# Gathers of the sorted rows tied to the second products of the last dense block

## The chip, the cores and the metric

The kernel runs on one core of one Trainium2 chip. The metric is device time in microseconds (us) of one execution; the median of a few executions is compared. A profiled execution has a span (first to last instruction of the program) and, a little longer, a time of its own.

## What is computed

The input is x, 8 batches of 256 tokens with 128 features (2048 tokens). Two blocks follow each other, each a conditioning part and a layer of 8 experts with 512 hidden units. What matters here is the expert layer of the second block, which picks two experts for each token:

```
w, idx = top_k(softmax(xn @ gate_w), 2)
cw = weights of the two chosen experts, normalised
h = gelu(xn @ w1[e] + b1[e])
out_e = h @ w2[e] + b2[e]
output = sum over e of cw[e] * out_e, plus the residual
```

## The kernel before, in words

The 2048 tokens are four groups of 512. Of the second expert layer, groups 0 to 2 are computed **sorted**: each of their 12 blocks of 128 tokens is scattered twice (once for each chosen expert) into a table in DRAM, `scx`; 19 tiles of 256 sorted rows go through their expert; each tile's result is stored into `scy` in DRAM; and 24 indirect gathers (block i, choice k; number n = 2i + k) fetch the result rows back into `yg`, 128 rows of 128 floats each. Group 3 is computed **densely**, all 8 experts on all its 512 tokens.

Every expert layer is a row of units that run over TensorE (PE), ScalarE (ACT) and VectorE (DVE). A unit is a first product (`pe_m1`: 128 hidden units), a gelu, for a split unit a high part (ACT) and a low part (`lo_part`, L725, DVE), and a second product (`pe_m2`), which lies on PE's queue 4.2 units later. The units are numbered: first the dense units of the first layer (US = 128 of them), then two for each sorted tile, to UD = 166, then the 32 dense units of group 3. In this text dense unit n means number UD + n, n = 0 to 31. In group 3 even units are full precision (their second product is the two matmuls of L667) and odd units are split (three matmuls, L678 to L680; low part on DVE). First products of odd and even units are the three matmuls of L616 to L618.

Each second product adds one to the semaphore `s_m2` when it is complete, so `s_m2 >= UD + n + 1` means that dense unit n's second product is complete. The first product of unit u waits, through `bank_read`, until unit u - 4 has left its PSUM bank: for an odd unit that is its low part on DVE.

The order of the work is fixed by numbers: `at(queue, position, function)` puts a piece of work on an engine's queue, each queue is sorted by position once, and the engine then runs it in that order, waiting on semaphores. The position unit is one computing unit. On POOL the 24 gathers are the last 24 entries. On DVE, `weigh(i)` (L1905 and L1908) waits for both gathers of block i and forms the weighted sum of the two rows; on PE, `moe(i)` transposes that (L1918) 2.2 positions later. After four blocks, `add_moe` (L804) adds the transposed result to the output of a group, and SP stores the group (`store`, L1966). DVE's queue also holds, between these, for each dense expert `gated` (L772) and an addition (L794).

Counted from UD, the order on DVE at the end is: weigh 8 (22.6), gated (23.5) with its addition, add_moe of group 1 (23.95), weigh 9 (24.3), low part 23 (24.4), weigh 10 (26.0), low part 25 (26.4), gated (27.5) with its addition, weigh 11 (27.7), low part 27 (28.4), low part 29 (30.4), add_moe of group 2 (30.75), and the rest of group 3. PE runs, at the same count, first product 27, second product 23 (27.2), first product 28, second product 24 (28.2), transpose 10 (28.2), first product 29, second product 25 (29.2), transpose 11 (29.9), first product 30.

Of the kernel before, what the change touches and what calls it, by code (L numbers as in the profile page):

```python
# [127 lines left out]
def build_adaln_ffn(nc, t, out):  # L128
    STEPS = step_order()
    NS0 = 32  # L130
    US = 4 * NS0
    UD = US + 2 * NTL
# [17 lines left out]
    with ExitStack() as ctx:  # L150
# [3 lines left out]
        def sem(name):  # L154
            return ctx.enter_context(nc.semaphore(name))
# [151 lines left out]
        s_m2 = sem("s_m2")  # L307
# [1578 lines left out]
        def gather(i, k):  # L1886
            n = 2 * i + k

            def fn(pool):
                if n == 0:  # L1890
                    for z in range(NY):
                        pool.wait_ge(t_ys[z], 16 * ((NTL + NY - 1 - z) // NY))
                    pool.wait_ge(t_pl, 1)
                    pool.wait_ge(s_m2, US)
                pool.indirect_dma_start(yg[:, n, :], None, scy, bass.IndirectOffsetOnAxis(idx2[:, k, i:i + 1], 0))\  # L1895
                    .then_inc(t_yg[i], 16)
            return fn
# [199 lines left out]
```

## Time and profile before

| what | us |
|---|---|
| median of 3 runs | 356.56 |
| lowest and highest of them | 355.7, 357.98 |
| profiled execution, its own time | 356.69 |
| its span | 354.9 |
| granted TensorE clock in it | 0.995 |

The profile lists instructions by engine with start, duration and the idle time before them. For a DMA the duration is the time on the issuing engine; the landing of its data is given apart, counted from the issue's start. A wait for several semaphores is put down to the one that came last by the profile.

### The profile page before, as it was taken

What the parts mean: (1) busy time and instruction counts of PE and PEld (TensorE: products, weight loads), DVE (VectorE), ACT (ScalarE), POOL (GpSimd) and SP (SyncE); (2) the same over time, 40 slices, a digit from 0 to 9 for tenths busy, and PEclk for the clock granted to TensorE, in tenths of its full rate; (3) what the DMA queues carried; (4) which work ended last, traced back from release to release, by engine and by line L of the source; (5) the groups of instructions that cost most, each with busy time, mean ns of one, the idle gap of its engine ahead of it and who ended that gap; (6) DMA issues with size and microseconds to landing.
All of it is one profiled execution on the core that took longest, in us unless ns stands there. A gap on an engine that the chain in (4) does not pass through costs nothing. (4 is left out here: it accounts for less than half of the span.)

```text
span 354.9 us, 7112 instructions
## 1 busy us (share of the span) xinstructions
PE 339.5 (96%) x2105; PEld 195.5 (55%) x2106; DVE 241.4 (68%) x728; ACT 238.3 (67%) x424; POOL 166.3 (47%) x167
## 2 busy tenths in 40 slices
PE   8889999999999999999989989989998999998994
PEld 5566653444444445455454445437897998543441
DVE  0355637877755676988888668347699897365774
ACT  1585566777777775767867747747687888765661
POOL 5499998200002764626866856810023500177720
PEclk9999999999999999999999999989999999999999
DMA  7649932520007656325553300131243322552321
GB/s 210 214 105 416 400 126 74 162 81 2 0 8 197 154 143 151 70 89 102 178 142 115 78 21 24 41 89 32 77 127 110 111 64 71 136 144 83 83 52 59
DMA packets 47232, 40.27 MB, mean 113 GB/s; under 512 B 7011, under 2 KB 41427, under 8 KB 47067
## 3 DMA queue, kind: packets, MB, share of 16 engines
q1 hardware_dynamic: 44600, 35.99, 35.2%
q0 software_dynamic: 1568, 3.18, 3.3%
q10 hardware_dynamic: 1026, 0.65, 0.6%
q8 instruction: 18, 0.29, 0.3%
q14 instruction: 20, 0.16, 0.1%
HBM read 28.14 MB, written 11.67 MB: 112 GB/s over the span
## 5 line engine op out<-in xcount | busy, mean ns | idle before, releaser
L725 DVE SCALAR_TENSOR_TENSOR l<-bank,h 128x512 f16<-128x512 f32 x118 | 80.3, 683 | 20.3 <-ACT h L713 18.1
L701 ACT ACTIVATE bank<-bank,b1f 128x512 f32<-128x512 f32 x80 | 52.9, 661 | 57.0 <-PE bank L618 56.9
L667 PE MATMUL bank<-h,w 128*128 128x512 f32 x160 | 82.6, 598 | 0.0
L794 POOL TENSOR_TENSOR acc<-acc,tmp 128x512 f32<-128x512 f32 x32 | 42.4, 1325 | 70.5 <-DVE tmp L772 58.7
L713 ACT ACTIVATE h<-bank 128x512 f16<-128x512 f32 x108 | 64.2, 595 | 3.7 <-PE bank L657 1.2
L701 ACT ACTIVATE h<-bank,b1f 128x512 f32<-128x512 f32 x80 | 54.9, 687 | 6.4 <-PE bank L618 5.4
L616 PE MATMUL bank<-xh,whl 128*128 128x512 f16 x128 | 48.6, 380 | 0.9 <-DVE l L725 0.6
L617 PE MATMUL bank<-xl,whl 128*128 128x512 f16 x128 | 48.6, 379 | 0.0
L618 PE MATMUL bank<-xh,whl 128*128 128x512 f16 x128 | 48.6, 379 | 0.0
L694 ACT ACTIVATE bank<-bank,b1f 128x256 f32<-128x256 f32 x76 | 30.8, 443 | 15.5 <-PE bank L595 13.3
L1895 POOL DMA_INDIRECT whl<-sorted_out,idx x24 | 23.2, 967 | 31.5 <-PE bank L667 24.4
L667 PEld LDWEIGHTS bank<-h,w 128*128 128x128 f32 x160 | 30.5, 192 | 11.1
L772 DVE SCALAR_TENSOR_TENSOR tmp<-bank,b2T,Gs 128x512 f32<-128x512 f32 x28 | 20.9, 746 | 15.0 <-PE bank L680 15.0
L1813 POOL DMA_INDIRECT sorted_in<-xs,idx x24 | 27.0, 1125 | 8.7 <-issue 6.3
L655 PE MATMUL bank<-first,h 128*128 x152 | 27.6, 220 | 0.0
L656 PE MATMUL bank<-first,h 128*128 x152 | 27.5, 220 | 0.0
L657 PE MATMUL bank<-first,l 128*128 x152 | 27.5, 219 | 0.0
L616 PEld LDWEIGHTS bank<-xh,whl 128*128 128x128 f16 x128 | 12.9, 101 | 23.7 <-DVE l L725 9.3
L680 PE MATMUL bank<-l,w 128*128 128x512 f16 x64 | 24.3, 379 | 0.0
L679 PE MATMUL bank<-h,w 128*128 128x512 f16 x64 | 24.3, 379 | 0.0
L678 PE MATMUL bank<-h,w 128*128 128x512 f16 x64 | 24.2, 379 | 0.0
L617 PEld LDWEIGHTS bank<-xl,whl 128*128 128x128 f16 x128 | 12.5, 98 | 20.1 <-issue 14.5
(220 smaller groups left out, 657.1 us busy)
## 6 DMA issues: line engine op xcount, KB each, us to landing
Gs<-gates SPq DMA_DIRECT2D x40, 256.0 KB, 5.0
wraw<-in_w SPq DMA_DIRECT2D x16, 512.0 KB, 4.0
sorted_in<-zer SPq DMA_DIRECT2D x14, 448.0 KB, 6.1
wraw<-sorted_in SPq DMA_DIRECT2D x19, 128.0 KB, 2.2
sorted_out<-yo SPq DMA_DIRECT2D x19, 128.0 KB, 1.8
first<-in_xtm SPq DMA_DIRECT2D x1, 1024.0 KB, 8.4
mg<-in_gbc SPq DMA_DIRECT2D x8, 128.0 KB
w<-in_w SPq DMA_DIRECT2D x8, 128.0 KB, 2.3
```

What stands on the lines that cost most here:

```text
L616: pe.matmul(o[:, :], w_h, a, start=True, stop=False)
L617: pe.matmul(o[:, :], w_h, b_, start=False, stop=False)
L618: pe.matmul(o[:, :], w_l, a, start=False, stop=True).then_inc(s_m1, 1)
L655: pe.matmul(oo, a, w_h, start=(c == 0 and k == 0 and z == 0), stop=False, skip_group_check=True)
L656: pe.matmul(oo, a, w_l, start=False, stop=False, skip_group_check=True)
L657: last = pe.matmul(oo, b_, w_h, start=False, stop=(c == 1 and k == 1), skip_group_check=True)
L667: pe.matmul(o[:, :], w2[:, e, j * 128:j * 128 + 128], h32[:, nfull[u] % NH, :], start=(c == 0), stop=(c == 3))\
L694: last = act.activation(bank[u % 4][:, k * TS:k * TS + TS], bank[u % 4][:, k * TS:k * TS + TS], ACT.Gelu, bias=b1f[1][:, 2 * c + k:2 * c + ...
L701: act.activation(o, bank[u % 4][:, :], ACT.Gelu if layer else ACT.Gelu_apprx_tanh, bias=b1f[layer][:, e * 4 + c:e * 4 + c + 1], scale=1.0 ...
L713: eng.activation(dst, bank[u % 4][:, :], ACT.Copy, scale=HS).then_inc(s_hia, 1)
L725: dve.scalar_tensor_tensor(l16[:, slot(u), :], bank[u % 4][:, :], HS, h16[:, slot(u), :], ALU.mult, ALU.subtract).then_inc(s_lo, 1)
L794: eng.tensor_tensor(a, a, tmp[:, i % NTMP, :], ALU.add).then_inc(s_acc, 1)
```

## The change

The single wait `s_m2 >= US`, which only the first gather has (it protects memory that `yg` shares with weights of the first layer), is replaced. Every gather n now waits until dense unit n's second product is complete. The other waits of the first gather stay. Since the last dense units are numbers 24 to 31, gather 23 waits for dense unit 23.

```
                     pool.wait_ge(t_pl, 1)
-                    pool.wait_ge(s_m2, US)
+                pool.wait_ge(s_m2, UD + n + 1)
                 pool.indirect_dma_start(yg[:, n, :], None, scy, ...
```

## Rows read from the trace of the kernel before

**Rows 1.** The page, busy time, share of the span and instructions of each engine.

```profile
PE 339.5 (96%) x2105; PEld 195.5 (55%) x2106; DVE 241.4 (68%) x728; ACT 238.3 (67%) x424; POOL 166.3 (47%) x167
```

**Rows 2.** The chain that ended last, around 318 to 326: start us, us, what.

```profile
318.04 5.67 DMA whl<-sorted_out,idx
...
323.81 0.30 DVE mo L1905
...
324.41 0.69 DVE l L725
...
325.23 0.38 PE bank L616
```

**Rows 3.** Timeline of POOL: gathers 12, 13 and 23 of the 24.

```profile
324.29 1.01 POOL L1895 DMA_INDIRECT whl<-sorted_out,idx  x1 [0.31 <-issue]
325.61 0.94 POOL L1895 DMA_INDIRECT whl<-sorted_out,idx  x1 [0.30 <-issue]
...
338.32 0.94 POOL L1895 DMA_INDIRECT whl<-sorted_out,idx  x1 [0.31 <-issue]
```

**Rows 4.** Timeline of PE, the last 35 us: start us, us, line, operation.

```profile
322.51 1.02 PE L667 MATMUL bank<-h,w 128*128 128x512 f32 x2
...
326.31 0.38 PE L680 MATMUL bank<-l,first 128*128 128x512 f16 x1
...
335.20 0.38 PE L680 MATMUL bank<-l,first 128*128 128x512 f16 x1
...
338.12 0.38 PE L680 MATMUL bank<-l,first 128*128 128x512 f16 x1
...
339.94 0.38 PE L616 MATMUL bank<-xbh,first 128*128 128x512 f16 x1
...
341.02 0.38 PE L680 MATMUL bank<-l,first 128*128 128x512 f16 x1
...
342.86 0.38 PE L616 MATMUL bank<-xbh,first 128*128 128x512 f16 x1
...
344.15 0.27 PE L1918 MATMUL bank<-ident,mo 128*128 128x128 f32 x1
```

**Rows 5.** Timeline of POOL around two scatters that wait (189 and 217).

```profile
189.73 1.03 POOL L1813 DMA_INDIRECT sorted_in<-xs,idx  x1 [2.36 <-DVE idx L1721]
...
217.08 1.09 POOL L1813 DMA_INDIRECT sorted_in<-xs,idx  x1 [0.17 <-issue]
```

**Rows 6.** Timeline of DVE, the instruction that released the scatter at 189.73.

```profile
189.22 0.22 DVE L1721 TENSOR_REDUCE idx<-oh 128x8 uint32<-128x64 f32 x1
```

**Rows 7.** L1895's landings; gathers starting in 333.2:336.9, 328.1:330, 338.3:339, 331.9:332.1.

```profile
DMA to landing us min/median/max: 2.5/2.5/2.6
...
DMA to landing us min/median/max: 3.5/3.8/4.0
...
DMA to landing us min/median/max: 3.3/3.3/3.3
...
DMA to landing us min/median/max: 3.4/3.4/3.4
```

**Rows 8.** Timeline of SP's queue, the store of group 1.

```profile
338.04 0.35 SPq L1966 DMA_DIRECT2D out_T<-acc  x1
```

**Rows 9.** Timeline of DVE, weigh 10 to weigh 11.

```profile
339.17 0.27 DVE L1905 TENSOR_SCALAR mo<-whl,wA 128x128 f32<-128x128 f32 x1
339.47 0.35 DVE L1908 SCALAR_TENSOR_TENSOR mo<-whl,wA,mo 128x128 f32<-128x128 f32 x1
339.74 0.68 DVE L725 SCALAR_TENSOR_TENSOR l<-bank,h 128x512 f16<-128x512 f32 x1
341.54 0.75 DVE L772 SCALAR_TENSOR_TENSOR tmp<-bank,b2T,Gs 128x512 f32<-128x512 f32 x1 [1.12 <-PE bank L680]
342.33 0.69 DVE L794 TENSOR_TENSOR acc<-acc,tmp 128x512 f32<-128x512 f32 x1
...
342.94 0.28 DVE L1905 TENSOR_SCALAR mo<-whl,wA 128x128 f32<-128x128 f32 x1
343.25 0.35 DVE L1908 SCALAR_TENSOR_TENSOR mo<-whl,wA,mo 128x128 f32<-128x128 f32 x1
```

## Prediction before the change was run

> **What bounds the kernel now.** I read the page first: PE is busy for 96% of the span [rows 1], so the end is set by PE's queue, and a change on POOL costs time only where it makes PE wait, or where it delays what follows PE's last product. Next I read the chain of waits, to see whether the gathers ever stand on the path. They do once: a gather that started at 318.04 took 5.67 us to land, weigh 3 waited for it on DVE, a low part was queued behind weigh 3, and PE's first product at 325.23 waited for that low part [rows 2]. The reader should see the order of things there: gather, weigh, low part, first product. That is how a late gather reaches PE. Weighing and low parts share DVE's queue, in a fixed order. The chain also gives the small delays between them: from landing to weigh 318.04 + 5.67 = 323.71 to 323.81, so 0.10; from the end of a low part (324.41 + 0.69 = 325.10) to PE at 325.23, so 0.13 [rows 2]. Last I read the timelines of POOL, PE and DVE over the last 35 us, to set each gather's start beside the second product that it will have to wait for.
>
> **The wait removed.** `s_m2 >= US` was met when the first layer ended, long before the gathers. The first gather waits in fact for the last stores of sorted rows. The page puts that wait down to a matmul, because `s_m2` keeps counting. Removing it is worth nothing, and the new wait of gather 0 names a product that is complete before those stores have landed.
>
> **Gathers 0 to 12: no change.** Gather 12 starts at 324.29 [rows 3]; dense unit 12's second product ends at 322.51 + 1.02 = 323.53 [rows 4]. Add the time that POOL takes from a release to the start of an indirect DMA: the scatter at 189.73 was released by the DVE instruction that ended at 189.22 + 0.22 = 189.44, so 0.29 [rows 5, 6]. 323.82 is before 324.29, so gather 12 still starts when POOL comes to it, and the earlier ones have more room. An extra wait that is already met adds little: the scatter at 217.08 has waits of its own and stands 0.17 behind the work before it, less than the 0.30 between plain gathers [rows 3, 5]. From both sides, then, 0 to 0.3 for the whole first half; I take 0.
>
> **Gathers 13 to 23: delayed.** Unit 13's product ends at 326.31 + 0.38 = 326.69 [rows 4], so gather 13 starts at 326.98 in place of 325.61 [rows 3]. From there on gathers go at PE's pace and not at POOL's, and the gap grows: unit 23's product ends at 341.02 + 0.38 = 341.40, so gather 23 starts at 341.69 in place of 338.32, 3.4 us later [rows 3, 4]. Nothing else is queued behind gathers on POOL; each waiting gather holds only later gathers. Who waits for them is DVE (weigh), and behind weigh on DVE the low parts, and behind those PE.
>
> How long does a gather take to land? Three with no other transfer of note took 2.5 to 2.6; two near the first output store took 3.5 and 4.0; the one that began 0.28 after the store of group 1 took 3.3; and one with no store around took 3.4 [rows 7, 8].
>
> **Where the delay meets PE.** Three places are tight, all with the same sum.
>
> Gather 19, weigh 9, low part 23, first product 27. Unit 19 ends at 335.20 + 0.38 = 335.58 [rows 4]. Add 0.29 (POOL), 2.5 (landing), 0.10 (DVE starts), 0.57 from weigh to low part (339.17 to 339.74 [rows 9]), 0.68 for the low part [rows 9] and 0.13 (PE): 339.85. First product 27 starts at 339.94 [rows 4]. It fits with 0.09 to spare: no cost.
>
> Gather 21, weigh 10, low part 25, first product 29. Unit 21 ends at 338.12 + 0.38 = 338.50, so gather 21 starts at 338.79, 0.75 after the store of group 1 was issued at 338.04 [rows 4, 8]. I take 3.3, the row nearest to it, between 2.5 and 4.0 [rows 7]. It lands at 342.09, weigh 10 starts at 342.19, the low part ends at 342.19 + 0.57 + 0.68 = 343.44, PE goes on at 343.57. First product 29 now starts at 342.86 [rows 4], so PE stands for 0.71.
>
> Gather 23, weigh 11, transpose 11. Undisturbed (no store is near it): 341.69 + 2.5 + 0.10 = 344.29 for weigh 11, which takes 343.25 + 0.35 - 342.94 = 0.66 [rows 9], and 0.13 to PE: 345.08 against 344.15 now [rows 4], which is 0.93. But weigh 11 is also behind DVE's own queue: after the late low part 25 (343.44) come gated and its addition (341.54 to 342.94 when they run back to back, 1.40 [rows 9]), so weigh 11 starts at 344.84, ends at 345.50, and the transpose starts at 345.63. That is 1.48 later than now, of which 0.71 was lost already at first product 29 and 0.77 is new.
>
> What comes after transpose 11 on PE (first product 30, second products 26 to 31) runs without a gap worth naming, and the last gated, addition and store follow the last product. No gather is left to wait for and nothing catches up, so the end moves by the whole 1.48.
>
> Bounds of this sum. Low: gather 21 lands in 2.5; then weigh 10 starts at 341.39, PE's first product 29 is free at 342.77 and isn't held, weigh 11 waits for gather 23 alone, and 0.93 is left; with POOL released as quickly as PE (0.13 in place of 0.29), 0.77. High: gather 21 takes 4.0, 0.7 more: 2.18. The nearest row to gather 21 is the 3.3 one, so I keep 1.5.
>
> The gather's landing time is the term that counts most at transpose 11, and the rows give 2.5 for it undisturbed [rows 7]. The Trainium skill ("DMA: Bandwidth & Descriptors", Anatomy of one DMA) fits a DMA issued from GpSimd with 2.0 us plus its bytes over 436 GB/s, which for a gather of 64 KB is an estimate of 2.15. By that, the undisturbed end would be 0.35 less, 0.6 late in place of 0.93. The rows disagree with it, and they decide.
>
> **The sum.** The profiled execution took 356.69, 0.13 over the median of 356.56. With 1.5 added to the median: 358.0.
>
> **The rivals.**
>
> No change that can be seen: the gathers are late but the cover holds. For it speaks that a gather now lands well ahead of its weigh, that the order leaves 2.75 us (341.40 to 344.15 [rows 4]) between the product and the transpose, and that fewer gathers are in flight together. Against it speaks that the steps between them add up to 3.68. For it to hold, landing would have to take under 1.6 us; none does [rows 7]. That most gathers' waits are met anyway (13 of 24) is the way in which the change would not do what it says. At most a few tenths would be seen: 356.6 to 356.9.
>
> Slower by more than 1%: the three tight places are hit one after the other. If gather 19 takes 3.4, as one did with no store near [rows 7], first product 27 starts 0.9 - 0.09 = 0.81 late; PE's later products, which release gathers 20 to 23, then move by 0.81 as well, and the 1.48 comes on top: 2.3. If gather 23 also takes 4.0 in place of 2.5 [rows 7], weigh 11 waits for it and some 0.9 more is lost (344.29 + 1.5 = 345.79 against 344.84): 3.2, and with a landing of 5.67 as in [rows 2] it would be 4.9. The mechanism is a loop: PE late, gather late, weigh late, PE later still. It passes 1% (3.6 us) when gather 19 lands about 1 us late and gather 23 some 2 us late; I price it in the middle of 3.2 and 4.9, at 4, which is 360.5.
>
> Faster: the stall that is there now would have to go, the PE wait behind the gather at 318.04. Without it PE would have come to 325.23 earlier by 1 to 1.5 us, and if the tail were covered too: 355.3. Against it, that gather isn't moved: its wait is met by then, as worked out above.
>
> **How the numbers follow.** The forecast (358.0; own range 356.9 to 359.2, which is 0.77 to 2.18 with about half a microsecond for the median of a few runs) gets 0.62. No visible change gets 0.20, slower by more than 1% 0.14, faster 0.04. Executions of before lie between 355.7 and 357.98, so that differences under 1% (3.6 us) can hardly be told from none. The range goes down to 356.3, which takes in most of the no-change case, and up to 360.2, which takes in the start of the slower one. The classes: faster by over 1% has 0.02 (even the faster rival is only 0.4% faster), slower by over 1% has 0.14, within 1% has 0.84.
>
> **What would show each step.** Gather 12 should start as now (about 324.3) and gather 13 some 1.4 later; from there gathers should lie 1.3 to 1.7 apart in place of 1.25, each about 0.3 after its second product, with POOL's idle time put down to matmuls of L667 and L680. DVE's wait for gathers at L1905 should be longer than now and lie at weigh 8 to 11, and PE should show idle time before first product 29 (released by L725) and before transpose 11 (released by L1908), 1.5 us in sum, and none before first product 27. After transpose 11 the distance to the end should be as now. I would be wrong if a wait on POOL cost time even when met (gathers before number 13 move), if the release to the gather took much more than 0.29, or if landings in the tail, which I read from gathers in a denser stream, came out otherwise.

## The result, and the profile after

The changed kernel takes 358.07 us (median of 20 runs, 356.19 to 359.92) against 356.6 (20 runs, 354.64 to 357.98): 1.0043 times as long, 95% interval 1.0028 to 1.0059, which is 1.0 to 2.1 us more. The forecast was 358.0.

The page has the same shape as before: PE is busy for nearly the whole span, which is 357.0 us here.

```profile
PE 340.8 (95%) x2105; PEld 197.0 (55%) x2106; DVE 240.6 (67%) x728; ACT 238.2 (67%) x424; POOL 166.6 (47%) x167
```

The gathers, timeline of POOL in the changed kernel (numbers 12, 13, 21 and 23). They answer to [rows 3].

```profile
325.28 0.95 POOL L1895 DMA_INDIRECT whl<-sorted_out,idx  x1 [0.30 <-issue]
327.88 0.94 POOL L1895 DMA_INDIRECT whl<-sorted_out,idx  x1 [1.66 <-PE bank L680]
...
339.69 0.94 POOL L1895 DMA_INDIRECT whl<-sorted_out,idx  x1 [0.45 <-PE bank L680]
...
342.63 0.94 POOL L1895 DMA_INDIRECT whl<-sorted_out,idx  x1 [0.49 <-PE bank L680]
```

This execution was already 0.99 behind the one of before when gather 12 started (325.28 against 324.29). That part has another cause, told at the end. Gather 13 starts 327.88 - 325.61 = 2.27 later, so 1.28 of its own, and gather 23 4.31 later, so 3.3 of its own. The idle time in brackets has changed its releaser from "issue" to PE's second products: the gathers go at PE's pace.

What became of that, timeline of PE in the changed kernel. The rows are first product 27, unit 23's last matmul, first product 29 and transpose 11; they answer to [rows 4].

```profile
340.90 0.38 PE L616 MATMUL bank<-xbh,first 128*128 128x512 f16 x1
...
341.97 0.38 PE L680 MATMUL bank<-l,first 128*128 128x512 f16 x1
...
344.36 0.38 PE L616 MATMUL bank<-xbh,first 128*128 128x512 f16 x1 [0.36 <-DVE l L725]
...
346.24 0.33 PE L1918 MATMUL bank<-ident,mo 128*128 128x128 f32 x1 [0.42 <-DVE mo L1908]
```

First product 27 is 0.96 later than before, no more than the common lag. First product 29 is 1.50 later and now names the low part on DVE as its releaser; transpose 11 is 2.09 later and names the weighing. From the end of unit 23's second product (341.97 + 0.38 = 342.35) to transpose 11 it takes 3.89 in place of 2.75 (344.15 - 341.40 in [rows 4]). That stretch, 1.14 longer, holds the loss. Below it is called **the tail stretch** and read the same way in every trace; a lag that both of its ends share, such as the 0.99 of this execution, doesn't enter it. Behind it nothing changes: from the start of transpose 11 to the end of the last addition it takes 7.85 in place of 7.80.

Between the two PE rows lies DVE's queue, timeline of DVE in the changed kernel (weigh 10, low part 25, gated, its addition, weigh 11). It answers to [rows 9].

```profile
342.94 0.29 DVE L1905 TENSOR_SCALAR mo<-whl,wA 128x128 f32<-128x128 f32 x1 [2.19 <-DMA whl<-sorted_out,idx]
343.26 0.35 DVE L1908 SCALAR_TENSOR_TENSOR mo<-whl,wA,mo 128x128 f32<-128x128 f32 x1
343.53 0.68 DVE L725 SCALAR_TENSOR_TENSOR l<-bank,h 128x512 f16<-128x512 f32 x1
344.13 0.74 DVE L772 SCALAR_TENSOR_TENSOR tmp<-bank,b2T,Gs 128x512 f32<-128x512 f32 x1
344.90 0.69 DVE L794 TENSOR_TENSOR acc<-acc,tmp 128x512 f32<-128x512 f32 x1
345.51 0.28 DVE L1905 TENSOR_SCALAR mo<-whl,wA 128x128 f32<-128x128 f32 x1
```

DVE stands 2.19 us for gather 21, then runs without a gap to weigh 11, which doesn't wait for gather 23 at all: it is late behind the queue. Gathers 21 and 23 took this long to land (L1895, one gather each):

```profile
DMA to landing us min/median/max: 3.1/3.1/3.1
...
DMA to landing us min/median/max: 2.6/2.6/2.6
```

### The profile page after: what moved, and what is told of

Read it like the earlier page. It is cut to its first block and busy times, and to the rows that moved or that the text cites. A ratio compares the mean times of both kernels' runs of the same rounds, so it can differ in the third digit from the quotient of the medians.

```text
span 357.0 us, 7112 instructions
## 1 busy us (share of the span) xinstructions
PE 340.8 (95%) x2105; PEld 197.0 (55%) x2106; DVE 240.6 (67%) x728; ACT 238.2 (67%) x424; POOL 166.6 (47%) x167
## 5 line engine op out<-in xcount | busy, mean ns | idle before, releaser
L1895 POOL DMA_INDIRECT whl<-sorted_out,idx x24 | 23.1, 964 | 34.8 <-PE bank L667 27.4
```

## Experiments

The theory: the loss is a lack of cover at two places of PE's queue, first product 29 (gather 21) and transpose 11 (gather 23), each behind a weighing on DVE. Rival A: a wait on a gather costs in itself. Rival B: the loss arose before the gathers. Others are named where they come up. The times are medians; the ratio stands against the kernel before on the same chip. It comes from the single runs and isn't the quotient of the two medians, from which it can differ by 0.2%; where the two disagree, the ratio and its interval count. Where an experiment adds lines, L1897, L1910, L1920 and L1968 are the changed kernel's L1895, L1908, L1918 and L1966.

**Only waits that are met.**

```
+                if n < 13:
+                    pool.wait_ge(s_m2, UD + n + 1)
```

(The first gather keeps its old wait for `US` in this and the other partial versions.)

> Gathers 0 to 12 wait for their second product, gathers 13 to 23 do not. Theory (what costs is that gathers 21 and 23 land too late for the low part and the transpose behind them): those 13 waits are met when POOL comes to them, so no change, 356.6 (0 to 0.3 more), gather spacing still 1.25 us. Rival A (a wait on a gather costs in itself, whether met or not): 13/24 of the loss, about 357.4, spacing over 1.25 us. Rival B (the loss arose before the gathers, where the changed kernel's trace is already some 0.9 us later): nothing follows for this kernel.

Measured: 355.6 against 356.1, ratio 1.0003 (0.9987 to 1.0019). The tail stretch is 341.58 - 338.84 = 2.74. The timeline of POOL in this kernel, three gathers whose wait is met:

```profile
318.50 0.94 POOL L1897 DMA_INDIRECT whl<-sorted_out,idx  x1 [0.30 <-issue]
319.75 0.94 POOL L1897 DMA_INDIRECT whl<-sorted_out,idx  x1 [0.30 <-PE bank L680]
321.00 0.94 POOL L1897 DMA_INDIRECT whl<-sorted_out,idx  x1 [0.30 <-PE bank L667]
```

The spacing is 1.25 and the gap 0.30, as without the waits, though the profile now prints a product as releaser: the bracket names who came last, not who cost. Rival A falls.

**One gather alone.**

```
+                if n == 23:
+                    pool.wait_ge(s_m2, UD + n + 1)
```

> Only gather 23 waits, for dense unit 23. Theory: the transpose of block 11 stands alone in the way: 0.26 to the start, 2.5 landing, 0.1, 0.66 weighing and 0.06 to PE, against 2.75 of cover, so PE stands 0.8 to 0.9 before transpose 11 and not before first product 29; the time is 357.4 to 357.5. Rival A: one wait of 24, 356.6 to 356.7. Rival B: 356.6, with the stretch from the first gather to the end as before (42.9 us to the last instruction).

Measured: 356.8 against 356.1, ratio 1.0033 (1.0011 to 1.0054). Timeline of PE in this kernel, unit 23's last matmul and transpose 11:

```profile
339.28 0.38 PE L680 MATMUL bank<-l,first 128*128 128x512 f16 x1
...
343.33 0.33 PE L1920 MATMUL bank<-ident,mo 128*128 128x128 f32 x1 [0.76 <-DVE mo L1910]
```

The tail stretch is 343.33 - 339.66 = 3.67, that is 0.92 more than before; the prediction worked out 0.93 for this place by itself. From unit 13's product on, PE stands nowhere else. One wait of 24 makes most of the loss, and by cover alone. Rival B falls with it: the loss is found in the tail, wherever else two executions differ.

**The other place alone.**

```
+                if n == 21:
+                    pool.wait_ge(s_m2, UD + n + 1)
```

> Only gather 21 waits, for dense unit 21; gathers 22 and 23 follow it at POOL's pace, 1.25 us apart. Theory: weigh 10 and low part 25 are late as in the changed kernel, so PE stands 0.5 to 0.7 before first product 29, and weigh 11 is late behind DVE's queue, another 0.6 to 0.8 before transpose 11: nearly the whole loss, 357.8 to 358.1. Rival A: one wait of 24, 356.7. Rival B: 356.6.

Measured: 356.4 against 356.1, ratio 1.001 (0.9986 to 1.0034), so less than expected. The rows show why: of POOL gather 21, of SP the store of group 1, of PE unit 23's last matmul and transpose 11.

```profile
338.46 0.94 POOL L1897 DMA_INDIRECT whl<-sorted_out,idx  x1 [2.59 <-PE bank L680]
...
337.74 0.35 SPq L1968 DMA_DIRECT2D out_T<-acc  x1
...
340.72 0.38 PE L680 MATMUL bank<-l,first 128*128 128x512 f16 x1
...
344.50 0.33 PE L1920 MATMUL bank<-ident,mo 128*128 128x128 f32 x1 [0.42 <-DVE mo L1910]
```

Gather 21 starts 0.72 after the store here and landed in 2.6, not 3.1. First product 29, where a stall of 0.5 to 0.7 was expected, is held by 0.06 only (it starts 1.52 after the end of unit 23's product, in place of 1.46), and what is left is the way through DVE's queue to weigh 11. The tail stretch is 344.50 - 341.10 = 3.40, 0.65 more. Of the two steps that were expected one came; the other hangs on how long gather 21 takes to land.

**Both places together, and the change again.** The condition is now `n in (21, 23)`, run beside the changed kernel, unaltered.

> Only gathers 21 and 23 wait, each for its own dense unit. Theory: these two are the whole cost. Same as the changed kernel if gather 21 again meets the store of group 1: it is issued about 0.7 after that store here, as when it waited alone and landed in 2.64, and not 0.4, so 0.93 to 1.2 in that stretch, and 0.9 to 1.3 in time. Rival E (the other late gathers, 13 to 20 and 22, bear a part through weigh 6 to 9): under 0.7.

> The changed kernel once more, beside the next three on one chip. Expected: 1.0 to 1.6 slower than the kernel before; in its trace the stretch from the end of dense unit 13's second product to the last addition 26.3 to 26.6 us, against 25.25 in the kernel before, whatever the clock did ahead of the gathers.

Measured on one chip: 356.83 for the two waits, ratio 1.0024 (1.0003 to 1.0044), and 357.3 for all 24, ratio 1.0046 (1.0025 to 1.0067). Tail stretches from the timelines of PE: 344.23 - 340.72 = 3.51 for the two waits (0.76 more), 342.75 - 338.77 = 3.98 for the changed kernel (1.23 more). In the longer stretch from unit 13 to the last addition, the second execution of the changed kernel has 26.55 (end of the addition 350.60, end of the product 323.67 + 0.38), in the expected 26.3 to 26.6. The two waits, then, make most of the loss, less than the 0.93 to 1.2 that was expected of them in that stretch. A single trace is no finer than some 0.2: gather 23 alone gave 0.92, with a landing of 2.58, and the pair 0.76, with one of 2.41. Since the intervals of the two ratios overlap, rival E, a part of the other gathers, is not excluded.

One way in which the others can bear a part shows in the traces. With all of them late, weigh 8 and the additions behind it are late too, so the store of group 1 comes later and closer to gather 21; and gather 20 is late as well, and still on its way when gather 21 starts. The landing times of gather 21 in five traces, and of gather 23 in one more (two earlier, an experiment below):

| kernel, gather | start after the store of group 1 | the gather before it | landing |
|---|---|---|---|
| changed, 21 | 0.42 | on its way for another 1.15 | 3.15 |
| changed, second execution, 21 | 0.54 | on its way for another 1.16 | 3.22 |
| only 21, 21 | 0.72 | landed 1.06 earlier | 2.64 |
| only 21 and 23, 21 | 0.72 | landed 1.11 earlier | 2.66 |
| changed, store held back, 21 | no store near | on its way for another 1.1 | 2.47 |
| two earlier, 23 | 0.72 | on its way for another 1.38 | 3.3 |

The last line is read from these rows, of POOL gathers 22 and 23, of SP the store, and the landing of gather 23:

```profile
335.06 0.94 POOL L1895 DMA_INDIRECT whl<-sorted_out,idx  x1 [0.30 <-PE bank L667]
336.38 0.94 POOL L1895 DMA_INDIRECT whl<-sorted_out,idx  x1 [0.38 <-PE bank L680]
...
335.66 0.35 SPq L1966 DMA_DIRECT2D out_T<-acc  x1
...
DMA to landing us min/median/max: 3.3/3.3/3.3
```

At the same distance of 0.72, then, a gather took 2.6 or 3.3, so the distance to the store alone doesn't set the landing time. The store is needed for the long landing of gather 21 (fifth line). Whether it became long because the store is closer, or because gather 20 is on its way beside both, was not separated; the last line speaks for the second.

**Without the store.** The fifth line of that table is this kernel:

```
                 sp.wait_ge(s_acc, done1[g])
+                if g == 1:
+                    sp.wait_ge(t_yg[TA - 1], 32)
```

> The changed kernel, with the output store of group 1 held back until both gathers of block 11 have landed, so that no store is in flight beside gather 21. Theory: gather 21 lands in 2.5 and not 3.2, PE does not stand before first product 29, and transpose 11 alone costs 0.8 to 0.9: 357.4 to 357.5, that is 0.3 to 0.6 less than the changed kernel. Rival C (the landing of gather 21 is long because POOL or DVE holds it up and not because of the store): 358.0, gather 21 still at 3.1 or more.

Measured: 356.47 against 356.37, ratio 1.0009 (0.9989 to 1.0028). Timeline of PE in this kernel, the same two rows:

```profile
338.77 0.38 PE L680 MATMUL bank<-l,first 128*128 128x512 f16 x1
...
342.61 0.33 PE L1918 MATMUL bank<-ident,mo 128*128 128x128 f32 x1 [0.55 <-DVE mo L1908]
```

Tail stretch 342.61 - 339.15 = 3.46, 0.71 more than before, and 0.43 and 0.52 less than in the two executions with the store beside it. PE doesn't stand before first product 29. Rival C falls: gather 21 lands in 2.47 once the store is away. By the ratios this kernel is some 1.2 us faster than the changed one, twice the 0.3 to 0.6 that was expected. The two were not run on one chip, and the interval reaches to 1.0 us over the kernel before, so it takes in the 0.71 of the tail stretch.

**The same waits two units earlier, and two later.** The bound is `UD + n - 1` in the first kernel and `UD + n + 3` in the second.

> Every gather n waits for dense unit n - 2 in place of n (its bound is UD + n - 1). Gather 23 then starts about 0.45 later than in the kernel before and not 3.4. Theory: 2.9 us more cover at each place, so none of the three is felt: 356.6 (0 to 0.3 more), though every gather still has a wait. Rival A: the loss of the changed kernel stays, since it has as many waits: 358.0. Rival B: 356.6 to 358, by chance.

> Every gather n waits for dense unit n + 2 in place of n (its bound is UD + n + 3). Theory: the cover between product and transpose shrinks by two units, 2.9 us, and PE then stands before each transpose from about block 5 on, 0.8 us at first and 3 at the last; since PE's own products release the next gathers, the stalls add up: 8 to 15 us more than before, 365 to 371. Rival A (cost per wait): as the changed kernel, 358. Rival B: 356.6 to 358.

Measured: 355.38 against 356.1, ratio 0.9999 (0.9977 to 1.0022), for two earlier. Timeline of PE, unit 23's last matmul and transpose 11:

```profile
338.64 0.38 PE L680 MATMUL bank<-l,first 128*128 128x512 f16 x1
...
341.76 0.27 PE L1918 MATMUL bank<-ident,mo 128*128 128x128 f32 x1
```

All 24 waits are there, nearly all of them met when POOL comes to them, and the tail stretch is 341.76 - 339.02 = 2.74: nothing is lost there. Ahead of it, from the end of unit 13's product to that of unit 23's, this execution takes 15.00 in place of 14.71, because gather 15, which started at POOL's own pace 0.6 after the store of group 0, took 5.2 to land and transpose 7 is late by it.

For two later it is 377.8 against 356.37, ratio 1.062 (1.0575 to 1.0665): 22 us more, beyond the 8 to 15 expected. The waits of PE in that kernel (who waited for whom, us in total, times, longest) and three rows of its timeline (transposes 5, 9 and 11):

```profile
PE bank L1918 <- DVE mo L1908: 15.5, 8, 3.5
```

```profile
333.73 0.33 PE L1918 MATMUL bank<-ident,mo 128*128 128x128 f32 x1 [1.13 <-DVE mo L1908]
...
351.70 0.47 PE L1918 MATMUL bank<-ident,mo 128*128 128x128 f32 x1 [3.44 <-DVE mo L1908]
...
364.30 0.33 PE L1918 MATMUL bank<-ident,mo 128*128 128x128 f32 x1 [3.49 <-DVE mo L1908]
```

From transpose 5 on the stalls grow from 1.1 to 3.5, about as worked out, though not at every transpose; two more, of 1.48 and 1.72, lie at transposes 0 and 3, and all eight add up to 15.5. What wasn't reckoned with is that behind some of these stalls PE itself ran slower. Five stretches of that kernel (us, busy time and instructions of PE, PEld, DVE, ACT and POOL, then the granted clock, DMA share, GB/s):

```profile
326.00:334.00 8.00, 6.51 (x21) 2.71 (x21) 4.46 (x10) 3.21 (x5) 2.83 (x3) 0.79 0.21 57
334.00:341.00 7.00, 5.55 (x24) 2.47 (x22) 3.98 (x9) 3.90 (x6) 3.08 (x3) 1.00 0.14 40
341.00:346.00 5.00, 2.89 (x13) 1.24 (x12) 1.71 (x5) 0.69 (x1) 1.89 (x2) 1.00 0.09 26
...
352.00:359.00 7.00, 6.12 (x13) 1.97 (x12) 1.27 (x4) 1.95 (x3) 1.67 (x2) 0.59 0.04 9
365.00:372.00 7.00, 7.00 (x20) 2.67 (x18) 3.09 (x5) 1.95 (x3) 0.00 (x0) 0.78 0.10 37
```

A slower PE completes its products later, and these release the next gathers. PE's busy time times the missing share of the clock, in the three slow stretches, gives an estimate of 5.4 us. With the 15.5, less the 1.4 of stalls that the kernel before has too, that is 19.5 of the 22; the rest isn't placed. The step from 0 us (two earlier) over 1.5 (the change) to 22 (two later) for the same number of waits is the strongest evidence for cover as the cause.

**More cover.** `"weigh": 5.0` becomes 7.0 or 6.0, which puts weighing, transposes and additions of the sorted rows two positions, or one, later on their queues; once in the kernel before and once in the changed one.

> The kernel before, with every weighing, transpose and addition of the sorted rows two positions (two units, some 2.9 us) later on DVE's and PE's queues; the gathers stay. Theory: the stall that the kernel before has behind gather 7 (1.4 us on PE at 324.5 and 325.2) gets that much more cover and goes: 355.1 to 355.6. Rival D (the later additions and the store of group 2 lengthen the tail behind the last product): 356.6 or more.

> The changed kernel with the same shift of weighing, transposes and additions by two positions. Theory: the loss of the change is a shortage of cover of under 1 us at transpose 11 and under 1 us at first product 29, so with 2.9 more it vanishes, and this kernel is as fast as the kernel before with the same shift: 355.1 to 355.6, a difference of 0 to 0.3 between the two. Rival A (a cost of the waits themselves): 1.5 slower than the kernel before with the shift.

Measured: 354.03 against 356.37, ratio 0.9941 (0.9917 to 0.9964), from the kernel before, and 354.3, ratio 0.9951 (0.9934 to 0.9969), from the changed one. The two are alike within 0.4 by the ratios and 0.3 by the medians: with two units more cover the change costs nothing that shows. In both traces the profile lists no wait of PE from dense unit 0 on. In the kernel before PE's waits in that stretch are

```profile
PE bank L1918 <- DVE mo L1908: 1.0, 1, 1.0
PE bank L616 <- DVE l L725: 0.4, 1, 0.4
```

and in the changed one

```profile
PE bank L1918 <- DVE mo L1908: 1.4, 2, 0.9
PE bank L616 <- DVE l L725: 0.7, 2, 0.4
```

and both lines are gone with 7.0. Rival D falls. The gain, 2.1 by the ratio, is larger than the 1.0 to 1.5 expected. Two positions also shorten the way from transpose 11 to the last addition, and the gain might have come from there. The timelines of PE say no. The rows are unit 23's last matmul and the last matmul of all (unit 31), for the kernel before (its first row is in [rows 4]), the kernel before with 7.0, the changed kernel (its first row stands above) and the changed kernel with 7.0:

```profile
349.95 0.38 PE L680 MATMUL bank<-l,first 128*128 128x512 f16 x1
...
339.08 0.38 PE L680 MATMUL bank<-l,first 128*128 128x512 f16 x1
...
348.03 0.38 PE L680 MATMUL bank<-l,first 128*128 128x512 f16 x1
...
352.09 0.38 PE L680 MATMUL bank<-l,first 128*128 128x512 f16 x1
...
337.76 0.38 PE L680 MATMUL bank<-l,first 128*128 128x512 f16 x1
...
346.70 0.38 PE L680 MATMUL bank<-l,first 128*128 128x512 f16 x1
```

From the one to the other it is 8.93 in the kernel before and 10.12 in the changed one, and 8.95 and 8.94 with 7.0. So the end of the kernel before got no shorter, and the whole loss of the change is gone. The gain lies earlier: from the end of dense unit 0's second product to that of unit 13's it is 20.49 in the kernel before and 18.43 in both kernels with 7.0. Of these 2.06, the stalls that the profile lists are 1.4; the rest isn't placed. Either of these kernels beats both kernels of this study.

> The kernel before with weighing, transposes and additions one position later (some 1.45 us more cover). Theory: the stall behind gather 7 (0.9 to 1.4 on PE) is just covered: 1.0 to 1.9 faster than the kernel before. Rival F (the gain with two positions came from the shorter way from the last transpose to the end and grows with the shift): about half of that gain, 1.1.

> The changed kernel with the same shift by one position. Theory: transpose 11 needs 0.93 more than its cover, and more by 0.2 where gather 21 is long; one position gives 1.45, so the loss is gone and it lies within 0.3 of the kernel before with the same shift. Rival F: half of the loss, 0.7, is left.

Measured: 354.7 against 355.94, ratio 0.9983 (0.996 to 1.0005), and 355.27, ratio 0.999 (0.997 to 1.001). The difference between the two is 0.0007 in the ratios, 0.25 us, as expected of the theory; both intervals are too wide to tell it from rival F. The traces can: the stretch from unit 0 to unit 13 takes 18.43 in both kernels with 6.0, the whole gain of 7.0 and not half of it, so rival F falls. The gain in time is smaller than expected by the ratio, and the trace of each shows why in a new wait before the very last second product (unit 31), here in the kernel before with 6.0:

```profile
347.59 0.39 PE L678 MATMUL bank<-h,first 128*128 128x512 f16 x1 [0.73 <-DVE l L725]
```

With 6.0 the stall behind gather 7 is gone, but part of what it gave is spent at the last low part: from unit 23's last matmul to unit 31's it takes 9.84 in the kernel before and 10.12 in the changed one. With 7.0 it isn't spent. The 0.28 between the two is what 6.0 leaves of the loss.

## Why the prediction was right

**Time.** 358.0 against 358.07. The trace supports most of it: the tail stretch gives 1.14 and 1.23 in two executions, the sum said 1.48, and the measured difference is 1.47 with an interval from 1.0 to 2.1. The sum is 0.25 to 0.35 over what the traces place, so the agreement to the hundredth is luck.

**Gathers 0 to 12 unchanged, met waits free.** Right: gap 0.30 and spacing 1.25 with the waits, ratio 1.0003.

**Gathers 13 to 23 at PE's pace.** Right: 1.28 late at number 13 and 3.3 at number 23, where 1.37 and 3.4 were worked out. The release took 342.63 - 342.35 = 0.28; 0.29 was taken from a scatter.

**First product 27: no cost.** Right: 0.96 late against a common lag of 0.93 to 0.99.

**First product 29: 0.71.** The mechanism was right, the size a little off: (344.36 - 342.86) less the common 0.93 is 0.57. Two errors nearly cancelled. I had gather 21 start 0.75 after the store of group 1 and gave it the landing time of a gather that started 0.28 after; in the two kernels where it did start 0.72 after, it took 2.64 and 2.66. But in the changed kernel the store moves too, because the additions ahead of it stand behind late weighings, and gather 20 is on its way beside it; the distance is 0.42 to 0.54 and the landing 3.15 to 3.22. That the 3.3 of the sum came so near is luck in part: which of the two makes the landing long is open.

**Transpose 11: 0.93 undisturbed, 1.48 with DVE's queue.** The first is the 0.92 of gather 23 alone. The second is 1.14 to 1.23, smaller since gather 21 landed 0.1 to 0.2 sooner than 3.3 and DVE's instructions overlap a little (0.60 from the start of the low part to that of gated, where I added 0.68); smaller terms make up the rest. That weigh 11 stands behind the queue and not behind its own gather came out as worked out.

**The wait on DVE** was expected at weigh 8 to 11; it lies at weigh 7 to 10 (1.22, 0.62, 0.24 and 2.19), and weigh 11 has none. The sum had weigh 11 right and the list of signs didn't.

**The rivals.** No change to be seen is excluded by the interval. The loop of late PE and late gathers exists, but it needs a smaller cover: it is what two units later shows. Its price there was underestimated, in part since I reckoned with full clock. In the changed kernel it had no start: gathers 19 and 23 landed in 2.6, not 3.4 and 4.0 or more. The faster rival did not come: gather 7 wasn't moved, and the changed kernel has the stall behind it as before (first line of PE's waits under More cover, longest 0.9 against 1.0).

**Landing time of an undisturbed gather.** Nine gathers that stood behind a wait and had no store near (19 and 23 in both executions of the changed kernel, 19, 21 and 23 with the store held back, 23 alone and 23 in the pair) took 2.36 to 2.60. The fit of the Trainium skill ("DMA: Bandwidth & Descriptors", Anatomy of one DMA), by which I estimated 2.15, stays below all of them.

## What to carry to other kernels

A wait added to an engine that isn't the bottleneck costs nothing as long as the steps from its release to the consumer (start, landing, the consumer's own work, and what stands ahead of it on its queue) fit into the time that the bottleneck needs to come to that consumer. Add those steps up and compare them with that distance at each consumer, one by one; here the last two of twelve were too short, by 0.9 us and by a few tenths. When a transfer is made later, look for what it now meets (here a store that used to start as the gather was landing now starts just ahead of it, and the gather before it is late as well). And before removing the wait, see if the consumer's place on its queue can simply be moved.

## What the runs showed of the hardware

The clock granted to TensorE fell in one stretch ahead of the gathers, in some executions and not in others, with the same instructions up to there. In the stretch from 232 to 240 us it was, in the changed kernel, in the kernel before, and in the kernel with only met waits (columns as in the stretches above; a slower PE comes to fewer instructions in 8 us):

```profile
232.00:240.00 8.00, 7.26 (x30) 3.60 (x29) 4.52 (x9) 3.29 (x6) 1.26 (x1) 0.67 0.29 85
```

```profile
232.00:240.00 8.00, 6.97 (x32) 3.44 (x31) 4.51 (x9) 3.22 (x6) 1.27 (x1) 0.79 0.29 84
```

```profile
232.00:240.00 8.00, 6.97 (x45) 3.84 (x44) 5.56 (x11) 4.38 (x10) 1.26 (x1) 1.00 0.23 66
```

The granted share there is a mean of its two levels, 1.2 and 2.4 GHz; PE had 0.7 to 1.0 us without work in that stretch in each of the three. In the second execution of the changed kernel it was 1.00, so the dip isn't of the change. This is where the 0.93 to 0.99 us came from by which the changed kernel's first profiled execution was late: it is 0.07 behind the kernel before at a matmul ahead of the dip (L1927, 232.27 against 232.20) and 1.02 at one behind it (L1385, 250.41 against 249.39), with the same program up to there. Of the runs of the kernel before beside the first four experiments, those with a mean granted clock under 0.9985 have a median of 356.14 (22 runs), those above 355.17 (8 runs). So two executions whose spans differ by 2 us may differ by half of it for a reason ahead of the change, and a stretch that starts behind that point says more than the span. The extra microsecond is placed by these rows; what brings the dip in one execution and not in another was not varied by an experiment.

In the kernel with waits two units later the granted clock was 0.79 in the 8 us behind a stall of 1.72 us and 0.59 in the 7 us behind one of 3.44, 0.78 behind one of 3.49, but 1.00 behind stalls of 1.13 and 1.45; in the changed kernel stalls of under 1 us left it at 1.00. No experiment varied the length of a stall by itself.
